# Last attention: 64 keys to each query, and the turn to query rows ahead of the projections

## What was changed

In stage 4 alone:

- the masks and scores by query and by key, the subtraction of the maxima, the exponentials, the values and the maxima work on the 64 keys of a query's own sequence. Each product over both sequences becomes two, one for each sequence (a = 0, 1), which land on partitions 0 to 63 and 64 to 127;
- `values` takes both sequences at once, with the keys of both on the 128 partitions. `vpad` has the values of sequence 0 in the first 16 columns of a head group's 32 and those of sequence 1 in the other 16, and is filled anew ahead of stage 4 (three fills on VectorE, between the statistics and `finish_stats(9)`); `values_in` is two instructions;
- `by_row` is eight products with parts of the identity in place of two transposes;
- `by_row(last)` stands ahead of `project(far)` and its waits, no longer behind it.

In the number of instructions that show on TensorE, an item has 129 matmuls before and 195 after: L524 16 and 16, L533 4 and 8, L556 16 and 16, L561 32 and 64, L571 16 and 32, L585 32 and 32, L595 2 and 16, all others 11.

```diff
--- before.py
+++ after.py
@@ -518,6 +518,9 @@
                     pe.sem_inc(S["pe_step"], 1)
+                    if s == 4:
+                        scores_of_own(I, half)
+                        return
                     for m in range(4):
@@ -533,6 +536,29 @@
                                   start=False, stop=True, skip_group_check=True).then_inc(S["a_ready"], 1)
+                def scores_of_own(I, half):
+                    t, j = I
+                    for m in range(4):
+                        keys_of = slice(m // 2 * NB, m // 2 * NB + NB)
+                        for c in range(2):
+                            of = slice((2 * half + c) * 32, (2 * half + c) * 32 + 32)
+                            pe.matmul(a_ps[c][32 * m:32 * m + 32, 0:HG * NB], identb[of, of],
+                                      bc(bias4(j)[of, m, keys_of], HG), start=True, stop=False, skip_group_check=True)
+                    if half == 0:
+                        pe.wait_ge(S["q_ready"], nth("q_ready", s, num(I)))
+                        pe.wait_ge(S["k_ready"], nth("k_ready", s, num(I)))
+                        pe.sem_inc(S["pe_step"], 1)
+                    for a in range(2):
+                        own = slice(a * NB, a * NB + NB)
+                        for c in range(2):
+                            of = slice((2 * half + c) * 32, (2 * half + c) * 32 + 32)
+                            by_head = high(kblk[of, j, 0:HG * nk]).rearrange("p (h n) -> p h n", h=HG)
+                            mm = pe.matmul(a_ps[c][own, 0:HG * NB], high(qs[of, j, own]), by_head[:, :, own],
+                                           start=False, stop=True, skip_group_check=True)
+                            if a:
+                                mm.then_inc(S["a_ready"], 1)
                 def turn_max(I):
@@ -547,6 +573,9 @@
                         pe.wait_ge(S["e_ready"], nth("e_ready", s, i - 1, 2, 2))
+                    if s == 4:
+                        scores_by_own_key(I)
+                        return
                     parts = 3 if s == 0 else 1
@@ -561,10 +590,39 @@
                                       start=False, stop=False, skip_group_check=True)
+                def scores_by_own_key(I):
+                    t, j = I
+                    for m in range(4):
+                        own = slice(m // 2 * NB, m // 2 * NB + NB)
+                        for g in range(NG):
+                            of = slice(g * 32, g * 32 + 32)
+                            mine = ps[own, 2 + g, 0:HG * NB].rearrange("p (h n) -> p h n", h=HG)
+                            pe.matmul(mine[:, :, 32 * (m % 2):32 * (m % 2) + 32], bias4(j)[of, m, own], bc(identb[of, of], HG),
+                                      start=m % 2 == 0, stop=False, skip_group_check=True)
+                    for k in range(HG):
+                        for a in range(2):
+                            own = slice(a * NB, a * NB + NB)
+                            for g in range(NG):
+                                of = slice(g * 32, g * 32 + 32)
+                                pe.matmul(ps[own, 2 + g, k * NB:(k + 1) * NB],
+                                          kblk[of, j, k * nk + a * NB:k * nk + a * NB + NB], qs[of, j, own],
+                                          start=False, stop=False, skip_group_check=True)
                 def less_max(I):
                     pe.wait_ge(S["mT_ready"], nth("mT_ready", s, num(I)))
+                    if s == 4:
+                        for k in range(HG):
+                            for a in range(2):
+                                own = slice(a * NB, a * NB + NB)
+                                for g in range(NG):
+                                    of = slice(g * 32, g * 32 + 32)
+                                    mm = pe.matmul(ps[own, 2 + g, k * NB:(k + 1) * NB], selb[of, k, 0:NB], mT[of, j, own],
+                                                   start=False, stop=True, skip_group_check=True)
+                        mm.then_inc(S["b_ready"], 1)
+                        return
                     for k in range(HG):
@@ -577,6 +635,16 @@
                     pe.wait_ge(S["e_ready"], nth("e_ready", s, num(I), 2, 2))
+                    if s == 4:
+                        for k in range(HG):
+                            for g in range(NG):
+                                of = slice(g * 32, g * 32 + 32)
+                                h = g * HG + k
+                                mm = pe.matmul(pv_ps[of, k * NB:(k + 1) * NB], vpad[:, j, 2 * (k % 2) + k // 2, of],
+                                               ex[:, j, h * NB:(h + 1) * NB], start=k == 0, stop=True,
+                                               skip_group_check=True)
+                        mm.then_inc(S["pv_ready"], 1)
+                        return
                     for b in range(2):
@@ -591,6 +659,17 @@
                     pe.wait_ge(S["pvs_ready"], nth("pvs_ready", s, num(I)))
+                    if s == 4:
+                        for k in range(HG):
+                            for a in range(2):
+                                own = slice(a * NB, a * NB + NB)
+                                by_head = tr_ps[own, :].rearrange("p (b g k e) -> p b k g e", b=2, g=NG, k=2)
+                                by_group = by_head[:, k // 2, k % 2, :, :]
+                                mine = ident.rearrange("p (g a e) -> p g a e", g=NG, a=2)[:, :, a, :]
+                                mm = pe.matmul(by_group, pv_sb[:, j, k * NB:(k + 1) * NB], mine,
+                                               start=k == 0, stop=True, skip_group_check=True)
+                        mm.then_inc(S["tr_ready"], 1)
+                        return
                     for b in range(2):
@@ -632,12 +711,14 @@
                         scores_by_query(nxt, False, 1)
+                    if has(-1) and s == 4:
+                        by_row(last)
                     if has(2):
                         project(far)
-                    if has(-1):
+                    if has(-1) and s != 4:
                         by_row(last)
@@ -937,6 +1018,10 @@
                     act.wait_ge(S["b_ready"], nth("b_ready", s, num(I)))
+                    if s == 4:
+                        act.activation(ex[:, j, c * 512:(c + 1) * 512].rearrange("p (g n) -> p g n", g=2),
+                                       ps[:, 2 + 2 * c:4 + 2 * c, 0:HG * NB], ACT.Exp).then_inc(S["e_ready"], 1)
+                        return
                     act.activation(ex[0:nk, j, c * 1024:(c + 1) * 1024], b_ps[c][0:nk, :], ACT.Exp
@@ -1292,6 +1377,15 @@
                     dve.wait_ge(S["vproj_ready"], nth("vproj_ready", s, num(I)))
+                    if s == 4:
+                        for a in range(2):
+                            own = slice(a * NB, a * NB + NB)
+                            mine = vpad[own, j, :, :].rearrange("p k (g m) -> p k g m", g=NG)
+                            ins = dve.tensor_tensor(mine[:, :, :, 2 * DH * a:2 * DH * a + DH],
+                                                    v_ps[own, :].rearrange("p (k g e) -> p k g e", k=HG, e=DH),
+                                                    rows[own, 0, :].rearrange("p (k g e) -> p k g e", k=HG, e=DH), ALU.add)
+                        ins.then_inc(S["vpad_ready"], 1)
+                        return
                     own = vpad[0:nk, j, :, :].rearrange("p k n -> p (k n)")
@@ -1300,11 +1394,12 @@
                     t, j = I
+                    wide = NB if s == 4 else nk
                     i = num(I)
                         dve.tensor_reduce(negmax[:, j, HG * g:HG * g + HG],
-                                          a_ps[g % 2][:, 0:HG * nk].rearrange("p (a n) -> p a n", a=HG),
+                                          a_ps[g % 2][:, 0:HG * wide].rearrange("p (a n) -> p a n", a=HG),
                                           AX.X, ALU.max, negate=True).then_inc(S["max_ready"], 1)
@@ -1577,6 +1672,10 @@
                 dve.wait_ge(S["dve_step"], chain[0])
+                link(dve.memset(vpad[:], 0.0))
+                for a in range(2):
+                    own = vpad[a * NB:(a + 1) * NB, :, :, :].rearrange("p j k (g m) -> p (j k) g m", g=NG)
+                    dve.memset(own[:, :, :, (2 * a + 1) * DH:(2 * a + 1) * DH + 1], 1.0)
                 finish_stats(9)
```

## The program it belongs to

```python
ln1 = _ln(hidden_states, ln1_weight, ln1_bias)                  # (64, 128, 128)
...
scores = jnp.einsum('sbhd,tbhd->bhst', q, k) / jnp.sqrt(jnp.float32(HEAD_DIM))
causal = jnp.tril(jnp.ones((S, S), bool))
attn = jax.nn.softmax(jnp.where(causal[None, None], scores, NEG), axis=-1)
attn_out = jnp.einsum('bhst,tbhd->sbhd', attn, v).reshape(S, B, H)
hidden_after_attn = hidden_states + attn_out @ proj_weight.T
...
```

## Where the time went without the edit

| | |
|---|---|
| median of 3 timed runs | 3376.16 us (3375.64 to 3383.22) |
| profiled execution, its time | 3387.81 us |
| profiled execution, its span | 3385.8 us |
| granted TensorE clock, mean | 0.905 of full speed |
| busy PE, PEld, DVE, ACT, POOL | 2735.7, 1890.6, 2155.1, 1558.6, 738.3 us |
| stage 4, first turn L489 to last stored result | 2404.1 to 2815.4 us of the span |

### Profiler output for the unedited kernel

How to read it: one execution, slowest core, us unless ns; L and a number is a source line. 1 busy time by engine, 2 the same in 40 slices (tenths; PEclk the granted TensorE clock), 3 DMA queues, 4 the chain that set the end, 5 groups by cost and what they waited for, 6 DMA issues and landing times.

```text
span 3385.8 us, 123504 instructions
## 1 busy us (share of the span) xinstructions
PE 2735.7 (81%) x46829; PEld 1890.6 (56%) x46829; DVE 2155.1 (64%) x6318; ACT 1558.6 (46%) x3530; POOL 738.3 (22%) x999
## 2 busy tenths in 40 slices
PE   2888887599998998899989699995599994319994
PEld 1666665477775444677754366663366663207773
DVE  5666666877776777677772477777677775612223
ACT  3444445355554333555554155556555553303331
POOL 1222230033331000000000233331000001764553
PEclk9999997599998999899989799997699995559997
DMA  7222234022223000000000011112200002112214
GB/s 207 70 68 70 68 72 153 16 48 51 51 51 122 1 0 0 16 10 10 10 7 0 9 22 20 20 20 60 66 21 21 22 22 66 52 42 72 65 44 161
DMA packets 247825, 161.41 MB, mean 48 GB/s; under 512 B 135893, under 2 KB 221819, under 8 KB 246663
## 3 DMA queue, kind: packets, MB, share of 16 engines
q1 hardware_dynamic: 238470, 145.67, 16.8%
q0 software_dynamic: 9216, 13.88, 1.2%
HBM read 107.89 MB, written 56.82 MB: 49 GB/s over the span
## 4 chain that ended last, share of the span: by engine, by line
PE 54%; DVE 17%; issue 11%; SPq 6%; DMA 5%; POOL 4%; ACT 2%; ACTq 0%; DVEq 0%; POOLq 0%
PE ps L585 8%; PE ps L524 6%; DVE negmax L1306 6%; PE ps L730 5%; PE ps L533 5%; PE ps L862 4%; PE ps L852 4%; DMA ffb<-b_dram 4%; POOL slots L1838 3%; PE ps L605 3%; PE ps L571 3%; PE ps L506 3%; DVE qk L1340 2%; SPq L361 2%; PE ps L600 2%
## 5 line engine op out<-in xcount | busy, mean ns | idle before, releaser
L1306 DVE TENSOR_REDUCE negmax<-ps 128x4 f32<-128x480 f32 (+1 forms) x1280 | 790.3, 659 | 324.4 <-PE ps L533 308.0
L940 ACT ACTIVATE ex<-ps 120x1024 f32<-120x1024 f32 (+1 forms) x640 | 659.9, 1033 | 240.0 <-PE ps L571 239.9
L1789 POOL TENSOR_SCALAR ffb<-ffb 128x480 bf16<-128x480 int32 (+1 forms) x128 | 232.5, 1816 | 619.9 <-PE ps L571 478.0
L561 PE MATMUL ps<-qk 32*120 32x128 f32 (+1 forms) x10240 | 362.2, 280 | 0.0
L585 PE MATMUL ps<-ex,vpad 120*32 120x128 f32 (+1 forms) x10240 | 355.1, 280 | 2.3 <-issue 1.4
L925 ACT COPY mT<-ps 128x128 bf16<-128x128 bf16 x320 | 85.2, 266 | 583.2 <-PE ps L539 583.2
L561 PEld LDWEIGHTS ps<-qk 32*120 32x120 f32 (+1 forms) x10240 | 316.7, 186 | 0.0
L585 PEld LDWEIGHTS ps<-ex,vpad 120*32 120x32 f32 (+1 forms) x10240 | 265.9, 111 | 57.3 <-issue 53.8
L1838 POOL DMA_INDIRECT slots<-xw,slot_of x128 | 132.1, 1032 | 582.4 <-DVEq L1684 540.9
L533 PE MATMUL ps<-qk 32*128 32x480 bf16 (+1 forms) x1280 | 252.8, 389 | 2.3 <-DVE qk L1287 1.7
L1287 DVE SCALAR_TENSOR_TENSOR qk<-ps,cols,cpack 128x480 f32<-128x480 f32 (+1 forms) x320 | 228.7, 715 | 40.0 <-ACT qk L919 40.0
(11 more groups left out here) (242 smaller groups left out, 5065.1 us busy)
## 6 DMA issues: line engine op xcount, KB each, us to landing
ffb<-b_dram SPq DMA_DIRECT2D x256, 90.0 KB, 2.4
ctxT<-in_ctxT SPq DMA_DIRECT2D x256, 60.0 KB, 1.8
ffb<-in_mask SPq DMA_DIRECT2D x256, 60.0 KB, 2.0
slots<-xw SPq DMA_DIRECT2D x1, 10560.0 KB, 31.0
h_all<-slots SPq DMA_DIRECT2D x40, 264.0 KB, 2.8
z<-xw SPq DMA_DIRECT2D x1, 8192.0 KB, 24.5
b_dram<-bparts SPq DMA_DIRECT2D x64, 90.0 KB, 1.9
w_sb<-in_L_W SPq DMA_DIRECT2D x2, 2048.0 KB, 10.2
```

Source lines behind the costliest of these rows:

```text
L561: pe.matmul(bank(g)[:, k * P:(k + 1) * P], kblk[of, j, k * nk:(k + 1) * nk], qs[of, j, :], start=False, stop=False, skip_group_check=True)
L940: act.activation(ex[0:nk, j, c * 1024:(c + 1) * 1024], b_ps[c][0:nk, :], ACT.Exp).then_inc(S["e_ready"], 1)
L1306: dve.tensor_reduce(negmax[:, j, HG * g:HG * g + HG], a_ps[g % 2][:, 0:HG * nk].rearrange("p (a n) -> p a n", a=HG), AX.X, ALU.max, negate ...
L1789: pool.tensor_scalar(mask4[:, j, :, :].rearrange("p c n -> p (c n)"), raw[:, j, :, :].rearrange("p c n -> p (c n)"), 0.0, MASKED, ALU.is_e ...
```

## Timing with the edit

Faster: a run takes 1.2% less time than it did.

The changed kernel took 3341.74 us (median of 4 runs, 3333.55 to 3344.60) beside 3376.41 for the kernel before; the ratio is 0.9883, with an interval from 0.9864 to 0.9903. That is 1.2% faster, or 39.5 us of 3376.4. The two medians alone lie 34.7 us apart, a ratio of 0.9897, which is inside that interval. 3328 was forecast, which is a ratio of 0.9857, in a range of 3308 to 3378.

The account below looks back on a forecast made before the run. TensorE's own work and a loop through VectorE were taken to bound each item nearly level. 0.80 us less for 62 items, -49.6, plus 1.1 for fills, gave -48.5 and 3328 us, range 3308 to 3378.

Parts of the forecast that it names:

- Values, masks, products by query: TensorE, last attention: L585's 32 instructions at half the columns fall from 0.86 to 0.43 us an item.
- Rival 1: TensorE column tiles load in turn, so L585 stays at 0.86 us: period 6.06, 3377 us; chance 0.13 with its like.
- Short pairs on eight tiles: TensorE's L571 and L561: 9 ns per load-and-matmul pair, so 32 take 0.28 us and 64 take 0.58.
- Rival 2: TensorE load-and-matmul pairs have a floor near 27 ns whatever their size: period 7.2, 3448 us; chance 0.12, from 17 ns on.
- The turn: TensorE, moved ahead of the projections: 0.40 us idle for ScalarE's L935, then 0.43 us of products plus 0.09 switch.
- What the move is for: Turn ahead of the projections on TensorE: counted as waiting for ScalarE's copy, 0.40 us idle, with the projections queued behind.
- VectorE and ScalarE: L1306 0.41 us, a pair 0.74; L940 0.60; L1297 +0.29; VectorE would allow L600 at 5.03, before TensorE's 5.32.
- Fills: VectorE, ahead of stage 4: three vpad fills, 0.91 us and two of 0.1 each, 1.1 us in all, unhidden.
- The sum: Last attention: period 5.26 instead of 6.06 us, 0.80 less over 62 items, -49.6; plus 1.1 gives -48.5 us.
- beginning and end at nothing: First and last items of the last attention: no gain counted, as they wait on chains of single instructions.
- The signs of being wrong: TensorE: starts over 17 ns apart, L585's successor unchanged, turn over 0.85 us, a gap every four items, clock below 1.00.
- Rival 3: TensorE's loop code no longer stays near the engine; one packet waited for in each of 14 turns, +17 us: 3345; chance 0.04.

Follow-up runs that it names:

- the first expectation: Changed kernel with the turn put back behind the projections: period 5.0 us and 3326 us expected; ratio to the kernel before 0.9934 measured.
- the loop of two in the kernel before: Kernel before the change, with TensorE's loop of the last attention over two items a turn instead of four: ratio 0.9998.
- a loop of two: Changed kernel with TensorE's loop of the last attention over two items a turn instead of four: ratio to the kernel before 0.9862, stage 367.2 us.

## Review

### Why the prediction was right

The main mechanism and the size of an item were right; from L679 the steps measure as follows (forecast, then measured, in us from the start of L600 or L679; the forecast is its t less 0.06).

| step | forecast | measured |
|---|---|---|
| L605 / L684 | 1.14 | 1.06 |
| L585 / L643 | 1.89 | 1.81 |
| second half, L524 / L546 | 2.47 | 2.40 |
| L533 / L557 | 2.70 | 2.63 |
| the turn | 3.35 | 3.00 |
| L498 | 3.87 | 3.62 |
| L556 / L601 | 4.39 | 4.26 |
| L600 / L679 | 5.26 | 5.25 |

- **Values, masks, products by query.** 0.59 us from L643 to L546, 0.58 forecast: four column tiles load and run side by side at 64 columns. Rival 1 (column tiles in turn) would have left 1.01.
- **Short pairs on eight tiles.** 9 ns were taken for both streams, between 6.5 and 14; L608 shows 11 and L622 6.5. L601 to L679 is 0.99 us where 0.87 was forecast, mis-sized by 0.12. L622 to L684 is 0.32 where 0.40 was. Rival 2 (27 ns) is refuted. The Trainium skill's 25 ns from start to start (TensorE: Matmul & The Clock Gate, "Wait — 56ns, not 53.3ns?") isn't seen where tiles differ, and the same page's 4 ns ("The mechanism" of Part 3) isn't reached in a long stream either: 10.5 and 11 ns. L546's burst of eight comes near it, 0.30 us with one taking 0.28, so some 3 ns.
- **The turn.** Its wait for ScalarE was forecast at 0.40 beyond the change of shape and is 0.12 (0.26 us of idle with it). The forecast set ScalarE's instructions end to end, 1.03 us from the end of the copy L914 to the end of L935. Measured it is 0.76, as each begins some 0.11 us before the one ahead ends. The turn itself takes 0.62 us where 0.52 was forecast, and the projections up to L601 0.64 where 0.52 was. These errors of 0.1 to 0.3 us cancel, so that 5.25 against 5.26 is better than the steps deserve.
- **What the move is for** was missed. The prediction saw in it a cost alone. It left out the wait of `project` for `vpad_ready`, which costs nothing in the trace of before and some 0.52 us an item once the work ahead of it is short, and which it had in view: it priced L1297's doubling, but looked at it on VectorE's loop alone. The number didn't suffer, as the move was in the change; a forecast for the narrow work alone would likely have said 5.0 us, as the first expectation did, where 5.70 was measured.
- **VectorE and ScalarE.** Reductions 0.42 and 0.76 a pair (0.41, 0.74), exponentials 0.60 (0.60), `values_in` 0.59 for two. Fills 1.15, and 1.5 with the waits around them (1.1). VectorE's L1340 ends 0.38 us ahead of its use, 0.35 forecast.
- **The sum.** 0.80 us times 62 was forecast; the periods give 0.84, since VectorE's jump, which was forecast nowhere, costs 0.27 us in four items where 0.42 us went by before (there too it isn't TensorE's jump, as the loop of two in the kernel before leaves 6.47). The stage is 49.3 us shorter in the profile without a second fall of the clock. 46.5 of them lie between the first and the last L679, where 49.6 was forecast, and 2.9 ahead of the first, where nothing was; less 1.5 for the fills that is 47.8 against 48.5. In the profile with the fall it is 43.2, less 1.5. So "beginning and end at nothing" was wrong both ways, and the errors nearly cancel in the better profile. 3341.74 lies 13.7 us above 3328; the 41.7 us of its own profile account for 6.8 of them, and the rest is within the spread of the timed runs (11 us in the first set) and not explained further.
- **The signs of being wrong.** Two that the prediction named did show. There is a gap once every four items, 0.27 us, but it is VectorE's jump and smaller than before. And the clock was below 1.00 for 10.2 us of one profile.
- **Rival 3** had the right resource and the wrong place. The loop of four items isn't read again (no packet from 2447 to 2729 us). What the slow items at both ends point to is code that runs for the first time and comes too slowly for the denser stream: packets are being moved there, a loop of two leaves fewer slow items, the kernel before has none, and a high clock doesn't remove them. No run changed the fetching alone. At eight items a turn the rival is true with its full force.

### What to carry to other kernels

When a change shortens the work on one engine, list every wait behind the shortened stretch, those too that cost nothing in the trace, and ask how late each release is against the new schedule: a reordering that looks like a cost may be there for one of them. Price short tiled matmuls from spacing between starts and not from columns: here halving the 64 columns once more won 0.05 us an item. And count instructions per microsecond as well as per turn: a loop that is denser by half may outrun the fetching of its own first pass, or stop fitting when it is unrolled further.

### What the runs showed of the hardware

- A pair of weight load and matmul on eight tiles of 32 x 64 costs 10.5 to 11 ns in a stream of 64 in f32, with 32 columns or with 64, and 6.5 ns in a stream of 32 in bf16 with 64 columns.
- A TensorE turn of eight items (8 x 390 loads and matmuls) took 91 packets of code more than one of four, and single waits of up to 3.8 us; one of four (4 x 390) isn't fetched again. At 195 pairs an item, items whose code runs for the first time took up to 6.6 us at the full clock, against 5.25, with a wait of 1.0 us in one that is shown; at 129 pairs they took the usual 6.05.
- TensorE's clock was at 1.2 GHz for the first 24 and 32 us of the stage in the two profiles of the changed kernel (23 before), and in one of them it fell again for 10.2 us behind 17.1 us in which TensorE was busy 15.0. Twenty matmuls ahead of the stage raised it for 6.8 us only.
